# Four-layer graph network on one core: in the last edge pass the target rows are gathered with an addition into the source rows' tile, instead of being added on VectorE

## The chip, the cores and the metric

The kernel runs on one core of a Trainium2 chip, in float32. The metric is the device time of one execution in microseconds (us), as the median of several runs; lower is better.

## What is computed

There are 50,000 nodes and 50,000 edges, which are sorted by target node. Four message-passing layers follow one another, each with a residual and a layer norm. A node's row has 160 numbers: 64 scalars and 32 vectors of three components. The change is in layer 3, whose core is this (shortened):

```python
src, dst = edge_index
msg_s = (s_n @ Ws_src)[src] + (s_n @ Ws_dst)[dst]          # rows of two tables, added
msg_v = einsum(v_n, Wv_src)[src] + einsum(v_n, Wv_dst)[dst]
w1 = rbf @ W_rbf
m1_s, m1_v = _cg_tp(msg_s, msg_v, y0, y1, w1[...])         # first tensor product
a = leaky_relu(m1_s @ W_alpha); a = sum(a * alpha_dot)     # logits, softmax over the edges of a target
val_s, val_v = sigmoid(m1_s @ Ws_val), (m1_v @ Wv_val) * gate
m2_s, m2_v = _cg_tp(val_s, val_v, y0, y1, w2[...])         # second tensor product
agg = segment_sum(alpha * heads(m2_s @ Ws_vlin, m2_v @ Wv_vlin), dst)
```

## The kernel before

The kernel is one program of nine passes: a preparation, and then an edge pass and a node pass for each layer. Between passes all engines meet at a barrier. The node pass of layer 2 leaves two tables in HBM, `table_a` (what an edge takes from its source node) and `table_c` (what it takes from its target node), each with 160 numbers per node.

The edge pass of layer 3 is `edges_layer3`. It handles T = 98 steps of 512 edges; a step is a tile of 128 partitions with SUB = 4 edges on each. Every engine has its own loop over the steps, written with `rolled(engine, T, stages, period)`: each stage is a function and a lag, so that in iteration s the stage works on step s minus its lag; `period` steps stand in one body of the loop. The engines are held together by semaphores alone. What each does for a step:

- SyncE (the SP queue) loads the edge indices (`load_index`), the edge features, a mask and the selection matrix, and stores results.
- GpSimd (POOL) gathers. `EdgeCommon.gather` issues eight indirect DMAs for a step, for each of the four edges of a partition one from `table_a` into tile `l3_e_g0` and one from `table_c` into tile `l3_e_g1` (L393). The profile writes both as `l_e_g`. There are two tiles of each (`deep=2`), so the gathers of step t wait until VectorE has read those of step t-2 (signal `rows`).
- VectorE (DVE) adds the two tiles into `rows` (L2049, in `open_rows`), forms products of its vector part with the edge's direction (L2052 to L2056), and later, in `make_first`, the first message (L2061 to L2076, signal `messages`). Between the two it does the stages of earlier steps: logits (L2080 to L2090), the opened values (L2096 to L2113), the weighting (L2141 to L2149), two scans (L2119, L2124) and the second message (L2130 to L2135). The order in one step is that of the list in the call of `rolled(dve, ...)`, so that `make_second` and `make_first` stand side by side: L2130, L2133, L2135, L2061, L2063, L2065 follow one another without a wait for another engine.
- TensorE (PE) makes the edge weights from the features (L1813, signal `w`, which L2069 waits for), turns each message tile (L1821) and multiplies it (L1840 to L1842, L1850 to L1852), and sums over edges of a target (L1860). L1893 is the turning of the maxima, the first matmul of a step's body.
- ScalarE (ACT) copies each turned tile out of PSUM (L1927), takes the values (L1995 to L1997), makes part of the second message (L1968 to L1976) and takes the sums (L425).

TensorE turns the next second message only after `messages` of the step that VectorE has just finished (L1870). At the end of an edge pass of the layers before, `add_rest` (L457) issues four indirect DMAs that add rows of SBUF to rows of HBM; the same place in layer 3 (L1792) has the same four DMAs without the addition.

Of the kernel before, what the change touches and what calls it, by code (L numbers as in the profile page):

```python
# [21 lines left out]
ALU = mybir.AluOpType  # L22
# [3 lines left out]
P = 128  # L26
SUB = 4
STEP = P * SUB
NS, NV = 64, 32
D = NS + 3 * NV  # L30
# [18 lines left out]
def reach(eng, sem, count):  # L49

    if isinstance(count, int) and count <= 0:
        return
    eng.wait_ge(sem, count)


def reach_gate(eng, sem, count, gate):

    if isinstance(count, int) and count <= 0:
        return
    eng.wait_ge(sem, count)  # L60
    eng.sem_inc(gate, 1)


def dma_count(t, p, each, period=2):

    if isinstance(t, int):
        return each * (t // period + 1) if t >= 0 else 0
    return (t - p) * (each // period) + each


def rolled(eng, steps, stages, period=2):

    deep = max(sum(stage[1:]) for stage in stages)
    head = max(deep + 1, period)
    while (steps - head) % period:
        head += 1

    def one(s, k, base):  # L80
        for f, lag, *also in stages:
            t = s + k - lag
            if isinstance(t, int) and not 0 <= t < steps + sum(also):
                continue
            f(t, (base + k - lag) % period)

    for s in range(head):
        one(0, s, 0)
    with eng.Fori(head, steps - period + 1, period) as i:
        for k in range(period):  # L90
            one(i, k, head)
    for s in range(deep):
        one(steps, s, steps)
# [1579 lines left out]
def edges_layer3(pr):  # L1673
# [8 lines left out]
    with ExitStack() as ctx:  # L1682
        sig = Signals(nc, ctx)
        sb = lambda n, shape, dt=F32: ctx.enter_context(nc.sbuf_tensor(f"l3_{n}", shape, dt))
        ps = lambda n, shape: ctx.enter_context(nc.psum_tensor(f"l3_{n}", shape, F32))
        two = lambda n, shape: [sb(f"{n}{p}", shape) for p in range(2)]
        width, lanes, ends = D + HEADS, SUB * HEADS, 2 * SUB
        ec = EdgeCommon(pr, ctx, sig, [(pr.table_a, 0), (pr.table_c, 2)], pr.sums[3], "rows", banks=1, sel_from_memory=True)
        half = STEP // 2
        feat = two("feat", [P, half])  # L1690
        rows, opened = sb("rows", [P, SUB, D]), sb("opened", [P, SUB, 3, NV])
        msg1, msg2 = two("msg1_", [P, SUB, 3 * P]), two("msg2_", [P, SUB, 3 * P])
        ve, c1, c2 = (two(n, [P, SUB, 3, NV]) for n in ("ve", "c1_", "c2_"))
        dot, crossed = two("dot", [P, SUB, NV]), sb("crossed", [P, SUB, 3, NV])
# [85 lines left out]
        @block.gpsimd  # L1780
        def _(pool):
            w_zero(pool)
            for m in (msg1, msg2):
                for p in range(2):
                    pool.memset(m[p][:, :, :], 0.0).then_inc(sig["msg_zeroed"], 1)
            for p in range(2):
                pool.memset(feat[p][:, :], 0.0).then_inc(sig["msg_zeroed"], 1)
            pool.memset(half_col[:, :], 0.5).then_inc(sig["msg_zeroed"], 1)
            rolled(pool, T, [(lambda t, p: ec.gather(pool, t, p), 0)], 4)
            pool.wait_ge(sig["rest_added"], 1)  # L1790
            for j in range(SUB):
                pool.indirect_dma_start(  # L1792
                    out=ec.sums, out_offset=bass.IndirectOffsetOnAxis(ap=pr.open_rows[:, j:j + 1], axis=0),
                    in_=ec.rest[:, j, :], in_offset=None,
                ).then_inc(sig["joined"], 16)
            pool.wait_ge(sig["joined"], 16 * SUB)
# [216 lines left out]
        def _(dve):  # L2013
# [29 lines left out]
                return e4[:, :, k:k + n].unsqueeze(3).to_broadcast([P, SUB, n, NV])  # L2043

            def open_rows(t, p):
                a, b = ec.rows_in[0][p], ec.rows_in[1][p]
                ec.gathered(dve, t, p)
                reach(dve, sig["messages"], t)
                dve.tensor_tensor(rows[:, :, :], a[:, :, :], b[:, :, :], ALU.add).then_inc(sig["rows"], 1)  # L2049
                v = rows[:, :, NS:D].rearrange("p j (i c) -> p j i c", i=3)  # L2050
                reach(dve, sig["rows"], t + 1)
                dve.tensor_tensor(ve[0][:, :, :, :], v, e_of(t, 1, 3), ALU.mult).then_inc(sig["ve1"], 1)  # L2052
                dve.tensor_tensor(c1[0][:, :, 0:2, :], v[:, :, 1:3, :], e_of(t, 3, 2), ALU.mult)
                dve.tensor_tensor(c1[0][:, :, 2:3, :], v[:, :, 0:1, :], e_of(t, 2, 1), ALU.mult)
                dve.tensor_tensor(c2[0][:, :, 0:1, :], v[:, :, 2:3, :], e_of(t, 2, 1), ALU.mult)
                dve.tensor_tensor(c2[0][:, :, 1:3, :], v[:, :, 0:2, :], e_of(t, 3, 2), ALU.mult).then_inc(sig["crosses1"], 1)  # L2056

            def make_first(t, p):
                m, v = msg1[p], rows[:, :, NS:D].rearrange("p j (i c) -> p j i c", i=3)
                reach(dve, sig["ve1"], t + 1)  # L2060
                dve.tensor_tensor(dot[0][:, :, :], ve[0][:, :, 0, :], ve[0][:, :, 1, :], ALU.add).then_inc(sig["dot1"], 1)  # L2061
                reach(dve, sig["crosses1"], t + 1)
                dve.tensor_tensor(crossed[:, :, :, :], c1[0][:, :, :, :], c2[0][:, :, :, :], ALU.subtract).then_inc(sig["crossed"], 1)  # L2063
                reach(dve, sig["dot1"], 2 * t + 1)
                dve.tensor_tensor(dot[0][:, :, :], dot[0][:, :, :], ve[0][:, :, 2, :], ALU.add).then_inc(sig["dot1"], 1)  # L2065

                reach(dve, sig["w"], t + 1)
                reach(dve, sig["mapped"], tiles_before_first(t - 2) + SUB)
                dve.tensor_tensor(m[:, :, :].rearrange("p j (b c) -> p j b c", b=6)[:, :, 0:6:5, :],  # L2069
                                  wh_ps[:, :, 0:2 * NS].rearrange("p j (b c) -> p j b c", b=2),  # L2070
                                  rows[:, :, 0:NS].unsqueeze(2).to_broadcast([P, SUB, 2, NS]), ALU.mult)
                dve.tensor_tensor(scaled(m), wh_ps[:, :, 128:160].unsqueeze(2).to_broadcast([P, SUB, 3, NV]), v, ALU.mult)
                reach(dve, sig["crossed"], t + 1)
                dve.tensor_tensor(cross(m), wh_ps[:, :, 192:224].unsqueeze(2).to_broadcast([P, SUB, 3, NV]), crossed[:, :, :, :], ALU.mult)
                reach(dve, sig["dot1"], 2 * t + 2)
                dve.tensor_tensor(m[:, :, NS:96], wh_ps[:, :, 160:192], dot[0][:, :, :], ALU.mult).then_inc(sig["messages"], 1)  # L2076

            def make_logits(t, p):
                reach(dve, sig["relu"], t + 1)
                dve.tensor_tensor(dotted[:, :, :], relu[p][:, :, :], dots[:, :].unsqueeze(1).to_broadcast([P, SUB, NS]),  # L2080
                                  ALU.mult).then_inc(sig["dotted"], 1)
                reach(dve, sig["dotted"], t + 1)
                dve.tensor_reduce(total[:, :, :], by_head(dotted[:, :, :]), AXX, ALU.add).then_inc(sig["total"], 1)
                reach(dve, sig["total"], t + 1)
                dve.tensor_tensor(logits[p][:, :, :], total[:, :, :], values[p][:, :, 0:HEADS], ALU.add).then_inc(sig["logits"], 1)

            def subtract_top(t, p):
                reach(dve, sig["top_turned"], t + 1)
                reach(dve, sig["ex"], t)
                dve.tensor_tensor(below[:, :, :], logits[p][:, :, :],  # L2090
                                  small_ps[:, P:P + lanes].rearrange("p (j h) -> p j h", j=SUB), ALU.subtract).then_inc(sig["below"], 1)
# [23 lines left out]
            def maxima(t, p):  # L2115

                reach(dve, sig["logits_turned"], t + 1)
                reach(dve, sig[f"mask_loaded{p}"], dma_count(t, p, 16))
                dve.tensor_tensor_scan(out=running[:, ::-1], data0=mask[p][:, P:0:-1], data1=small_ps[0:lanes, 0:P][:, ::-1],  # L2119
                                       initial=-BIG, op0=ALU.min, op1=ALU.max).then_inc(sig["running"], 1)  # L2120
                reach(dve, sig["running"], t + 1)
                reach(dve, sig["top_turned"], t - 1)
                reach(dve, sig["sides"], t - 1)
                dve.tensor_tensor_scan(out=top[p][:, :], data0=mask[p][:, 0:P], data1=running[:, :], initial=-BIG,  # L2124
                                       op0=ALU.min, op1=ALU.max).then_inc(sig["top"], 1)
# [11 lines left out]
            def weigh(t, p):  # L2137
# [12 lines left out]
                                  ex_of_vectors[:, :, :].rearrange("p (j h) k -> p j (h k)", j=SUB).unsqueeze(2).to_broadcast(  # L2150
                                      [P, SUB, 3, NV]), ALU.mult).then_inc(sig["weighted"], 1)

            rolled(dve, T, [(open_rows, 1), (make_logits, 3), (subtract_top, 4), (open_values, 3), (weigh, 4), (maxima, 3), (make_second, 3),
                            (make_first, 1)])

            flat = lambda x: x.rearrange("h t s -> h (t s)")
            dve.wait_ge(sig["end_tops"], 1)
# [153 lines left out]
```

## Time and profile before

| | |
|---|---|
| median of 3 runs | 6394.97 us (6389.43 to 6422.47) |
| the profiled execution: its own time | 6393.3 us |
| its span | 6391.5 us |
| edge pass of layer 3 in it (first gather to the last opened rows) | 4480.01 to 5783.25 us |
| busy share of the whole span | PE 75%, DVE 76%, ACT 60%, POOL 63% |

The device time is 1.8 us over the span. The shares are means over nine passes with different limits; the rows further down are of the one pass that is changed. Busy time leaves out register, branch and semaphore instructions and the issuing of DMAs by SyncE and ScalarE. An indirect DMA's row on POOL shows the time in which GpSimd writes its descriptors, not the transfer.

### The profile page before, as it was taken

The page shows a single profiled execution, that of the slowest core. Times are in us where ns is not written, and L with a number is a line of the kernel's source. Part 1 is how long each engine was busy: PE and PEld are TensorE (multiplying, and loading weights), DVE is VectorE, ACT ScalarE, POOL GpSimd, SP SyncE. Part 2 cuts the span into 40 slices and gives each one's busy share as a digit, 9 for nine tenths or more (in the row PEclk, how much of TensorE's full clock was granted, in tenths as well). Part 3 has the DMA queues.
Part 4 walks back from the last instruction along what each step waited for, and adds up shares of the span by engine and source line. Part 5 has one row for each costly group of instructions (what it writes and reads, how often), then busy time and mean ns, then how long its engine had stood idle before and what let it go on. Part 6 is the DMA issues. An engine that isn't in the chain of part 4 may idle for free. (4 is left out here: it accounts for less than half of the span.)

```text
span 6391.5 us, 143840 instructions
## 1 busy us (share of the span) xinstructions
PE 4789.8 (75%) x33666; PEld 4305.5 (67%) x33666; DVE 4864.4 (76%) x16917; ACT 3843.5 (60%) x10104; POOL 4055.8 (63%) x4009
## 2 busy tenths in 40 slices
PE   3444999944446887899899956665788888886777
PEld 3333888844445776899788845565677777775777
DVE  2112888859996776677677759997899999995887
ACT  0001555548885554799755539997566777664555
POOL 5776555547765665677566646664766666662776
PEclk6555999965658999899999988988899999997776
DMA  7765666658885665688665548997333333332776
GB/s 148 123 117 120 195 195 193 197 152 235 235 234 145 167 168 139 179 228 230 183 167 168 166 112 254 266 262 208 91 100 100 100 100 100 99 101 73 196 196 180
DMA packets 858859, 1057.60 MB, mean 165 GB/s; under 512 B 245652, under 2 KB 559862, under 8 KB 858656
## 3 DMA queue, kind: packets, MB, share of 16 engines
q1 hardware_dynamic: 647008, 700.82, 38.2%
q0 software_dynamic: 183552, 298.16, 20.3%
q10 hardware_dynamic: 28224, 57.82, 2.7%
q8 instruction: 24, 0.39, 0.0%
q14 instruction: 51, 0.42, 0.0%
HBM read 632.09 MB, written 424.17 MB: 165 GB/s over the span
## 5 line engine op out<-in xcount | busy, mean ns | idle before, releaser
L490 POOL DMA_INDIRECT n_s_rows<-sums,n_s_idx x1568 | 1599.8, 1020 | 648.4 <-issue 444.3
L393 POOL DMA_INDIRECT l_e_g<-table_a,l_e_gidx x1176 | 1177.8, 1002 | 805.1 <-DMA l_e_gidx<-in_edge_index 298.6
L425 ACT ACTIVATE l_e_out<-l_e_sums 128x192 f32<-128x192 f32 (+3 forms) x1568 | 484.7, 309 | 247.1 <-PE l_e_sums L688 133.5
L680 PE MATMUL l_m_ps<-l_w,l_turned 128*128 128x96 f32 (+2 forms) x3920 | 543.5, 270 | 0.1
L393 POOL DMA_INDIRECT l_e_g<-table_c,l_e_gidx x392 | 457.0, 1166 | 131.2 <-issue 131.2
L728 ACT ACTIVATE l_turned<-l_turn_ps 128x384 f32<-128x384 f32 (+1 forms) x784 | 335.0, 437 | 338.8 <-PE l_turn_ps L673 330.1
L680 PEld LDWEIGHTS l_m_ps<-l_w,l_turned 128*128 128x128 f32 x3920 | 525.9, 192 | 16.4 <-ACT l_turned L728 15.8
L1927 ACT ACTIVATE l_turned<-l_turn_ps 128x384 f32<-128x384 f32 x784 | 368.1, 482 | 275.6 <-PE l_turn_ps L1821 272.7
L393 POOL DMA_INDIRECT l_e_g<-table_x,l_e_gidx x392 | 392.4, 1001 | 171.8 <-issue 116.5
L211 POOL DMA_INDIRECT first<-first_rows,first_idx x392 | 381.1, 972 | 148.6 <-issue 137.0
L1110 PE MATMUL n_acc_a<-n_w,n_xa 128*128 128x160 f32 x784 | 227.8, 467 | 330.0 <-DMA n_xb<-in_xT_narrow 325.5
L1821 PE MATMUL l_turn_ps<-ident,l_msg 128*128 128x128 f32 x2352 | 393.4, 284 | 64.8 <-DVE l_msg L2076 29.0
L267 PE MATMUL p_acc_a<-p_w,p_xa 128*128 128x128 f32 x784 | 195.8, 430 | 318.7 <-DMA p_xb<-in_xT_narrow 313.3
L1110 PEld LDWEIGHTS n_acc_a<-n_w,n_xa 128*128 128x128 f32 x784 | 192.6, 310 | 355.2 <-issue 355.2
L267 PEld LDWEIGHTS p_acc_a<-p_w,p_xa 128*128 128x128 f32 x784 | 171.9, 323 | 340.9 <-issue 340.9
L688 PE MATMUL l_e_sums<-l_mapped,l_e_sel 128*128 128x192 f32 (+1 forms) x1568 | 396.5, 334 | 5.9 <-DVE l_mapped L779 3.5
L317 DVE TENSOR_TENSOR p_h<-p_acc_a,attr 128x512 f32<-128x512 f32 x98 | 67.8, 692 | 426.9 <-PE p_acc_b L268 287.3
L716 ACT ACT_TABLE_LOAD x2 | 2.6, 1283 | 618.9 <-PE l_hid_ps L656 618.9
L673 PE MATMUL l_turn_ps<-ident,l_tp_msg 128*128 128x128 f32 x1960 | 358.0, 285 | 19.2 <-DVE l_mapped L779 9.8
L1821 PEld LDWEIGHTS l_turn_ps<-ident,l_msg 128*128 128x128 f32 x2352 | 264.1, 149 | 123.7 <-issue 107.5
L1010 ACT ACTIVATE n_x<-n_z,n_norm_bias,n_norm_scale 128x160 f32<-128x160 f32 x784 | 341.5, 509 | 0.3 <-DVE n_norm_bias L1003 0.3
L1048 PE MATMUL n_f<-n_w,n_turn_wide 128*128 128x192 f32 x784 | 237.1, 389 | 130.1 <-ACT n_turn_last L1041 130.1
(282 smaller groups left out, 16199.1 us busy)
## 6 DMA issues: line engine op xcount, KB each, us to landing
l_e_drow<-in_dst_rows SPq DMA_DIRECT2D x294, 257.0 KB
table_x<-n_x SPq DMA_DIRECT2D x196, 320.0 KB, 4.1
n_x<-table_x SPq DMA_DIRECT2D x196, 320.0 KB
table_a<-n_f SPq DMA_DIRECT2D x196, 320.0 KB
sums<-l_e_out SPq DMA_DIRECT2D x98, 384.0 KB
sums<-l_e_out SPq DMA_DIRECT2D x98, 328.0 KB
sums<-l_e_out SPq DMA_DIRECT2D x98, 324.0 KB
table_a<-p_h ACTq DMA_DIRECT2D x98, 320.0 KB
```

What stands on the lines that cost most here:

```text
L211: pool.indirect_dma_start(out=pr.first, out_offset=bass.IndirectOffsetOnAxis(ap=first_idx[p][:, k:k + 1], axis=0), in_=first_rows[p][:, k: ...
L267: pe.matmul(acc_a[p][:, j, :], xa[p][:, j * P:(j + 1) * P], w[:, 0:P], start=True, stop=True)
L393: pool.indirect_dma_start(out=self.rows_in[k][p][:, j, 0:D], out_offset=None, in_=table, in_offset=bass.IndirectOffsetOnAxis(ap=self.gathe ...
L425: act.activation(self.out[p][:, j, 0:self.width], self.o_ps[k % 2][:, 0:self.width], ACT.Copy).then_inc(self.sig["out_ready"], 1)
L490: pool.indirect_dma_start(out=self.rows[p][:, j, :], out_offset=None, in_=self.sums, in_offset=bass.IndirectOffsetOnAxis(ap=self.idx[p][:, ...
L673: mm = pe.transpose(turn_ps[k % 2][:, q * P:(q + 1) * P], tp.msg[p][:, j, q * P:(q + 1) * P], pr.ident[:, :])
L680: mm = pe.matmul(m_ps[:, j, cuts[q]:cuts[q + 1]], turned[k % 2][:, q * P:(q + 1) * P], w[:, c_m + cuts[q]:c_m + cuts[q + 1]], start=True, ...
L688: pe.matmul(ec.o_ps[k % 2][:, 0:width], ec.sel[p][:, j, :], mapped[p][:, j, :], start=True, stop=True).then_inc(sig["summed"], 1)
L1010: ins = act.activation(out[:, j, :], z[:, j, :], ACT.Identity, bias=self.bias[q][:, j:j + 1], scale=self.scale[q][:, j:j + 1])
L1110: pe.matmul(acc_a[p][:, j, 0:D], xa[p][:, j * P:(j + 1) * P], w[:, 0:D], start=True, stop=True)
L1821: mm = pe.transpose(turn_ps[k % 2][:, q * P:(q + 1) * P], msg[:, j, q * P:(q + 1) * P], pr.ident[:, :])
L1927: act.activation(turned[k % 2][:, :], turn_ps[k % 2][:, 0:3 * P], ACT.Copy).then_inc(sig["turn_taken"], 1)
```

## The change

The two tables are no longer gathered into two tiles. The tile `l3_e_g0` exists four times (`deep=4`), `l3_e_g1` and `rows` are gone. GpSimd gathers the source rows of step t from `table_a`, and then, one step later in its loop (lag 1), gathers the target rows of step t-1 from `table_c` into the same tile with `compute_op=ALU.add`, so that the DMA adds them to what is there (L1797 of the changed kernel). Before these it waits for the four plain gathers of that step. VectorE waits for the signal `added` in place of `gathered` and reads the gathered tile itself. The tile is free again only when `make_first` has read it: gathers and index loads wait for `messages` of step t-4 in place of `rows` of step t-2 or t-4. VectorE's loop now has four steps in a body, for the four tiles; its other stages are the same.

```diff
-        ec = EdgeCommon(pr, ctx, sig, [(pr.table_a, 0), (pr.table_c, 2)], pr.sums[3], "rows", banks=1, sel_from_memory=True)
+        ec = EdgeCommon(pr, ctx, sig, [(pr.table_a, 0)], pr.sums[3], "messages", banks=1, sel_from_memory=True, deep=4)
+        added = [f"added{p}" for p in range(4)]
...
-        rows, opened = sb("rows", [P, SUB, D]), sb("opened", [P, SUB, 3, NV])
+        opened = sb("opened", [P, SUB, 3, NV])
...
-            rolled(pool, T, [(lambda t, p: ec.gather(pool, t, p), 0)], 4)
+
+            def add_second(t, p):
+                reach_gate(pool, sig[f"gathered{p}"], dma_count(t, p, 16 * SUB, 4), sig["pool_gate"])
+                for j in reversed(range(SUB)):
+                    pool.indirect_dma_start(
+                        out=ec.rows_in[0][p][:, j, 0:D], out_offset=None, in_=pr.table_c,
+                        in_offset=bass.IndirectOffsetOnAxis(ap=ec.gather_idx[p][:, 2 * SUB + j:2 * SUB + j + 1], axis=0),
+                        compute_op=ALU.add,
+                    ).then_inc(sig[f"added{p}"], 16)
+
+            rolled(pool, T, [(lambda t, p: ec.gather(pool, t, p), 0), (add_second, 1)], 4)
...
             def open_rows(t, p):
-                a, b = ec.rows_in[0][p], ec.rows_in[1][p]
-                ec.gathered(dve, t, p)
+                reach(dve, sig[f"added{p}"], dma_count(t, p, 16 * SUB, 4))
                 reach(dve, sig["messages"], t)
-                dve.tensor_tensor(rows[:, :, :], a[:, :, :], b[:, :, :], ALU.add).then_inc(sig["rows"], 1)
-                v = rows[:, :, NS:D].rearrange("p j (i c) -> p j i c", i=3)
-                reach(dve, sig["rows"], t + 1)
+                v = ec.rows_in[0][p][:, :, NS:D].rearrange("p j (i c) -> p j i c", i=3)
...
-                m, v = msg1[p], rows[:, :, NS:D].rearrange("p j (i c) -> p j i c", i=3)
+                m, rows = msg1[p % 2], ec.rows_in[0][p]
+                v = rows[:, :, NS:D].rearrange("p j (i c) -> p j i c", i=3)
```

On GpSimd, in the body of its loop in layer 3, these eight DMAs of one step stood in a row (`l3_e_gidx2` holds the step's indices):

```order
L393 DMA l3_e_g0_0<-table_a,l3_e_gidx2 128x160
L393 DMA l3_e_g1_0<-table_c,l3_e_gidx2 128x160
L393 DMA l3_e_g0_0<-table_a,l3_e_gidx2 128x160
L393 DMA l3_e_g1_0<-table_c,l3_e_gidx2 128x160
L393 DMA l3_e_g0_0<-table_a,l3_e_gidx2 128x160
L393 DMA l3_e_g1_0<-table_c,l3_e_gidx2 128x160
```

At the same place the changed kernel has, for each iteration, four plain gathers of one step and then four adding ones of the step before:

```order
L393 DMA l3_e_g0_2<-table_a,l3_e_gidx2 128x160 x4
L60 ISA
L1797 DMA l3_e_g0_1<-table_c,l3_e_gidx1 128x160 x4
L393 DMA l3_e_g0_3<-table_a,l3_e_gidx3 128x160 x4
L1797 DMA l3_e_g0_2<-table_c,l3_e_gidx2 128x160 x4
```

The number of DMAs is the same, eight for each step; four of them are now of the adding kind, and the last one that a step needs is an adding one.

On VectorE, where the first message of one step ends and the rows of the next are opened, the kernel before has:

```order
L2076 TENSOR_TENSOR l3_msg1_1<-l3_wh_ps,l3_dot0 128x4x32
L53 ISA
L2049 TENSOR_TENSOR l3_rows<-l3_e_g0_0,l3_e_g1_0 128x640
L53 REGISTER_ALU
L2052 ISA
L2052 TENSOR_TENSOR l3_ve0<-l3_rows,edge4 128x384
```

The changed kernel has there:

```order
L2088 TENSOR_TENSOR l3_msg1_1<-l3_wh_ps,l3_dot0 128x4x32
L2063 ISA
L2063 TENSOR_TENSOR l3_ve0<-l3_e_g0_2,edge4 128x384
L2064 ISA
L2064 TENSOR_TENSOR l3_c1_0<-l3_e_g0_2,edge4 128x4x64
```

The addition over 640 numbers a partition is gone, and nothing else of a step has moved.

## Rows read from the trace of the kernel before

**Rows 1.** The page, part 1: busy us, share of the span and instructions.

```profile
PE 4789.8 (75%) x33666; PEld 4305.5 (67%) x33666; DVE 4864.4 (76%) x16917; ACT 3843.5 (60%) x10104; POOL 4055.8 (63%) x4009
```

**Rows 2.** Busy us of the engines in layer 3's edge pass, TensorE clock, DMA.

```profile
4480.00:5790.00 1310.00, 1125.37 (x8601) 987.24 (x8601) 1243.17 (x3278) 893.13 (x2762) 850.51 (x784) 0.99 0.37 98
```

**Rows 3.** Tile `l_e_g`, 4600 to 5700 us: ns min/median/max, first and last start.

```profile
L2049 DVE TENSOR_TENSOR l_rows<-l_e_g x82: 824/826/827, 4605.3 to 5689.6; 128x640 f32<-128x640 f32 x82
```

**Rows 4.** Waits, 4600 to 5700 us: total us, times, longest us.

```profile
POOL l_e_g L393 <- DVE l_rows L2049: 199.1, 76, 2.8
...
ACT l_turned L1927 <- PE l_turn_ps L1821: 174.7, 246, 1.0
...
PE l_a_ps L1840 <- ACT l_turned L1927: 95.4, 165, 0.8
...
PE l_turn_ps L1821 <- DVE l_msg L2076: 11.7, 58, 0.3
```

**Rows 5.** Timeline of DVE, 5200 to 5227 us: start, duration, instruction.

```profile
5204.11 0.25 DVE L2130 TENSOR_TENSOR l_dot<-l_ve 128x128 f32<-128x128 f32 x1
...
5207.74 0.83 DVE L2049 TENSOR_TENSOR l_rows<-l_e_g 128x640 f32<-128x640 f32 x1
5208.73 0.56 DVE L2052 TENSOR_TENSOR l_ve<-l_rows,edge 128x384 f32<-128x384 f32 x1 [0.17 <-DVE l_rows L2049]
...
5217.44 0.25 DVE L2130 TENSOR_TENSOR l_dot<-l_ve 128x128 f32<-128x128 f32 x1
...
5219.17 0.67 DVE L2069 TENSOR_TENSOR l_msg<-l_wh_ps,l_rows 128x512 f32<-128x512 f32 x1
```

**Rows 6.** Timeline of PE, 5200 to 5227 and 5494 to 5521 us.

```profile
5207.45 0.23 PE L1893 MATMUL l_small_ps<-ident,l_top 16*128 16x16 f32 x1
...
5208.70 0.54 PE L1821 MATMUL l_turn_ps<-ident,l_msg 128*128 128x128 f32 x3 [0.28 <-issue]
...
5503.42 0.54 PE L1821 MATMUL l_turn_ps<-ident,l_msg 128*128 128x128 f32 x3 [0.55 <-ACT l_values L1997]
...
5508.30 0.87 PE L1821 MATMUL l_turn_ps<-ident,l_msg 128*128 128x128 f32 x6
...
5515.41 0.23 PE L1893 MATMUL l_small_ps<-ident,l_top 16*128 16x16 f32 x1
```

**Rows 7.** Groups of POOL, 4480 to 5800 us: busy us, mean ns, idle before.

```profile
L393 POOL DMA_INDIRECT l_e_g<-table_c,l_e_gidx x392 | 457.0, 1166 | 131.2 <-issue 131.2
L393 POOL DMA_INDIRECT l_e_g<-table_a,l_e_gidx x392 | 393.5, 1004 | 324.9 <-DVE l_rows L2049 213.1 <-issue 94.1 <-DMA l_e_gidx<-in_edge_index 17.6
```

**Rows 8.** Line L457, the adding scatter of 98 partitions.

```profile
L457 POOL DMA_INDIRECT sums<-l_e_rest,open_rows x12: 1502/1531/1583, 1329.5 to 3785.7; - x12
...
DMA to landing us min/median/max: 3.3/3.3/3.4
```

**Rows 9.** Line L1792, the same scatter without the addition.

```profile
L1792 POOL DMA_INDIRECT sums<-l_e_rest,open_rows x4: 945/954/979, 5852.6 to 5856.6; - x4
...
DMA to landing us min/median/max: 2.3/2.4/2.4
```

**Rows 10.** Timeline of POOL, 5200 to 5227 us, and one row from 5400.

```profile
5203.61 0.95 POOL L393 DMA_INDIRECT l_e_g<-table_a,l_e_gidx  x1 [0.30 <-issue]
5204.86 1.87 POOL L393 DMA_INDIRECT l_e_g<-table_c,l_e_gidx  x1 [0.30 <-issue]
...
5212.75 1.29 POOL L393 DMA_INDIRECT l_e_g<-table_c,l_e_gidx  x1 [2.26 <-issue]
...
5218.18 1.88 POOL L393 DMA_INDIRECT l_e_g<-table_c,l_e_gidx  x1 [0.30 <-issue]
...
5400.22 1.30 POOL L393 DMA_INDIRECT l_e_g<-table_c,l_e_gidx  x1 [2.25 <-issue]
```

**Rows 11.** Timeline of POOL, the first and a later gather of the pass.

```profile
4480.01 0.95 POOL L393 DMA_INDIRECT l_e_g<-table_a,l_e_gidx  x1 [17.65 <-DMA l_e_gidx<-in_edge_index]
...
4489.81 0.95 POOL L393 DMA_INDIRECT l_e_g<-table_c,l_e_gidx  x1 [0.30 <-issue]
...
4499.91 0.95 POOL L393 DMA_INDIRECT l_e_g<-table_c,l_e_gidx  x1 [0.30 <-issue]
```

**Rows 12.** Timeline of DVE, 4490 to 4560 us: the first two openings.

```profile
4492.31 0.87 DVE L2049 TENSOR_TENSOR l_rows<-l_e_g 128x640 f32<-128x640 f32 x1 [9.17 <-DMA l_e_g<-table_c,l_e_gidx]
...
4503.55 0.83 DVE L2049 TENSOR_TENSOR l_rows<-l_e_g 128x640 f32<-128x640 f32 x1 [5.99 <-DMA l_e_g<-table_c,l_e_gidx]
```

More of the change, by code:

```diff
@@ L1687, in edges_layer3 @@
         width, lanes, ends = D + HEADS, SUB * HEADS, 2 * SUB
-        ec = EdgeCommon(pr, ctx, sig, [(pr.table_a, 0), (pr.table_c, 2)], pr.sums[3], "rows", banks=1, sel_from_memory=True)
+        ec = EdgeCommon(pr, ctx, sig, [(pr.table_a, 0)], pr.sums[3], "messages", banks=1, sel_from_memory=True, deep=4)
+        added = [f"added{p}" for p in range(4)]
+        for n in added:
+            sig[n] = pr.lasting.enter_context(nc.semaphore(f"l3_{n}"))
+            sig.kept.append(n)
         half = STEP // 2
         feat = two("feat", [P, half])
-        rows, opened = sb("rows", [P, SUB, D]), sb("opened", [P, SUB, 3, NV])
+        opened = sb("opened", [P, SUB, 3, NV])
         msg1, msg2 = two("msg1_", [P, SUB, 3 * P]), two("msg2_", [P, SUB, 3 * P])
@@ L2151, in weigh @@
                                       [P, SUB, 3, NV]), ALU.mult).then_inc(sig["weighted"], 1)
-            rolled(dve, T, [(open_rows, 1), (make_logits, 3), (subtract_top, 4), (open_values, 3), (weigh, 4), (maxima, 3), (make_second, 3),
-                            (make_first, 1)])
+            rolled(dve, T, [(open_rows, 1), (lambda t, p: make_logits(t, p % 2), 3), (lambda t, p: subtract_top(t, p % 2), 4),
+                            (lambda t, p: open_values(t, p % 2), 3), (lambda t, p: weigh(t, p % 2), 4), (lambda t, p: maxima(t, p % 2), 3),
+                            (lambda t, p: make_second(t, p % 2), 3), (make_first, 1)], 4)
             flat = lambda x: x.rearrange("h t s -> h (t s)")
```

## The prediction, as it was put on record

> **What bounds the kernel now.** The page gives no bound for the change: VectorE is busy for 76% of the span, TensorE for 75% [rows 1]. The change touches one pass alone, so I read that pass. Its busy times by stage show VectorE at 1243.17 of 1310 us, TensorE at 1125.37, GpSimd at 850.51, and the DMA engines at 0.37 [rows 2]. The reader is to see there one engine at 95% and the transfers far from any limit.
>
> The pace comes from the opening of the rows: 82 of them between 4605.3 and 5689.6 us [rows 3], which is 1084.3 / 81 = 13.39 us a step. The waits between engines come next [rows 4]. VectorE is in none of them as the one that waits. GpSimd waits for VectorE's addition, 199.1 us in 82 steps, 2.43 us a step: it has that much slack. TensorE and ScalarE wait for one another, and hardly for VectorE: 11.7 us in all. That is the second thing to see. TensorE has no wait for VectorE of any size, though VectorE never stops; so the loop of TensorE and ScalarE must by itself be nearly as long as VectorE's. I work that out below, since it caps any gain.
>
> **What VectorE saves.** Gone is L2049, 826 ns [rows 3]. From its start to that of L2052, which has to wait for its result, pass 5208.73 - 5207.74 = 0.99 us [rows 5]. The wait for `messages` ahead of it stays and now falls on L2052. So VectorE's own step falls from 13.39 to 12.40 us, and 98 steps would give 97 us if nothing else were in the way.
>
> **What TensorE allows.** The shortest stretches of TensorE's body that the trace shows, one behind the other [rows 6]: L1893 to the second turning, 5208.70 - 5207.45 = 1.25; from there to the turning of the next first message, 5508.30 - 5503.42 = 4.88; from there to the next L1893, 5515.41 - 5508.30 = 7.11. Their sum is 13.24 us. In all three the waits are for ScalarE, which itself waits for TensorE, and no earlier message shortens them. VectorE is tied to this loop both ways (L2069 needs L1813's weights, TensorE's turning needs L2076). The pass can therefore not go below 13.24 us a step, which is 0.15 x 98 = 15 us of the 97. This is the reason why I don't expect a gain.
>
> **What GpSimd pays.** Its own step now: busy 457.0 + 393.5 = 850.5 us, idle put down to issue 131.2 + 94.1 = 225.3 us [rows 7], together 1075.8 / 98 = 10.98 us, of which 8 x 1.25 = 10.0 are eight starts at their usual distance (5204.86 - 5203.61 [rows 10]). The trace has no gather with an addition. The nearest row is the scatter with one: 1531 ns [rows 8] against 954 ns for the same scatter without [rows 9], which is 0.58 us more on GpSimd. It writes 98 partitions and not 128; taken as proportional, 0.58 x 128 / 98 = 0.75. The floor is nothing more at all. The plain gather of 128 partitions takes 0.95, no more than the plain scatter of 98, so I take the additional time as fixed: 0.58. GpSimd's step becomes 10.98 + 4 x 0.58 = 13.30 us (10.98 with the floor, 14.0 with the proportional price). Its slack of 2.43 us is gone. The waits for the plain gathers in the new stage cost nothing, since at least four other DMAs, 5 us, lie between the last of them and the first adding one, and they land some 1.5 us after the end of their issue (4492.31 - 4490.76 [rows 11, 12]).
>
> **What the extra 0.98 us in GpSimd's step is.** Once a step one DMA takes 1.87 or 1.88 us instead of 0.95 [rows 10]. Both such DMAs begin in the stretch in which VectorE runs L2130 to L2065, six operations with both inputs in SBUF and no wait for another engine between them: 1.73 us from 5217.44 to 5219.17, and a step earlier as much from 5204.11 [rows 5]. Both end 0.9 us behind the stretch, as if begun at its end. The DMA that was begun at 5203.61, before the stretch, was not lengthened. The Trainium skill, page "SBUF — State Buffer", says in its section "Who interferes with whom" that a VectorE instruction with two SBUF inputs contends with a GpSimd instruction that reads SBUF, and that the second to come is blocked fully. The trace agrees for this stretch, with 1.88 against 0.95 us; but it is the start of the DMA alone that is blocked, and operations that read the edge tile as their second input hardly do it. By the rule alone, every opening and closing operation would block, and removing L2049 would hand GpSimd 0.83 us a step; the rows show GpSimd waiting at that time anyway, so I count nothing.
>
> This lock matters more than before. Measured from L2052, the stretch begins at 8.71 us (5217.44 - 5208.73) and ends at 10.44 (5219.17 - 5208.73) [rows 5]. If GpSimd is the last to be ready, L2052 starts when the fourth adding DMA has landed: after its issue ends, 1.5 us as above for a plain one, plus what the addition costs in flight, (3.3 - 1.53) - (2.4 - 0.95) = 0.3 [rows 8, 9], so 1.9 us. GpSimd meanwhile begins the next step 0.30 after that end; its fourth adding DMA is due at 5.0 + 3 x 1.83 = 10.5 us, and the stretch lies at 1.9 - 0.3 + 8.71 = 10.3 to 12.0. It is caught. Then a closed loop sets the pace, opening, stretch, last adding DMA, landing, opening: 10.44 + 1.53 + 1.9 = 13.87 us, and 14.0 with the holes of GpSimd, 2.26 us at 5212.75 and 2.25 at 5400.22 [rows 10], fourteen steps later, so 0.16 us a step. If the landing takes over some 2.2 us, as in the second opening of the pass, 4503.55 - 4500.86 = 2.69 [rows 11, 12], the DMA slips in ahead of the stretch, GpSimd gets ahead and the pace falls back to 13.3.
>
> **The sum.** Before, L2052 of the last step began at 5783.25 + 0.99 = 5784.2. After: 4480.0 (first gather [rows 11]) + 5.0 (four plain gathers ahead) + 98 steps + 1.9. With 13.30 that is 5790, +6 us; with 14.0 it is 5859, +75 us. I choose the middle, 13.65 us, because the landings of the trace lie on both sides of the point that decides: 5824.6, +40 us. What follows the last opening is unchanged. Against the profiled execution's own 6393.3 us that gives 6433.7; the median of the runs is 1.7 us above that execution, so I say 6435 us.
>
> Costed at nothing: VectorE's larger loop body (the body of TensorE has four steps already, and VectorE would have 0.9 us a step of cover); the DMA engines, at a share of 0.37 [rows 2]; the later release of the tiles (index loads wait for `messages` of step t-4, done before SyncE comes to them, and four tiles cover it). Without VectorE's cover a body's loop edge is below 0.2 us.
>
> **The rivals.**
> - *GpSimd paces, between the two states* (my forecast): 13.45 to 13.85 us a step, 6415 to 6455 us. For it: both sums above. Chance 0.42.
> - *Nothing to measure.* The adding DMA slips past the stretch nearly always, or costs less than 0.58; TensorE's 13.24 or GpSimd's 13.30 holds. With 13.24 to 13.45: 6393 to 6415 us. For it: a lock that pushes GpSimd back only when it is ahead is steady. Against it: each hole of 2.26 us resets it. Chance 0.37.
> - *The closed loop in every step, or a dearer addition.* From 13.85 (the loop) to 14.4 (the loop with 0.75 for an addition, and a slower landing): 6455 to 6510 us. For it: all numbers of the loop are fixed but the landing. Chance 0.17.
> - *Faster.* An adding gather into SBUF costs GpSimd nothing more, and TensorE's loop shrinks once VectorE is earlier. VectorE's 12.40 us then bound: 98 x 0.99 = 97 us less, some 6 us later start: 6304 us; half of it 6350. It decides if TensorE's 13.24 is no floor. Against it: rows 6 show waits for ScalarE alone. Chance 0.04.
>
> **How the numbers follow.** A measurement of this kernel tells about 0.5%, 32 us, from no change, so slower means above 6427. The third case is slower, and about 0.32 of the first's 0.42; the second and the rest of the first are the same: slower 0.49, same 0.47, faster 0.04. The range cuts off the faster case, the lowest part of the second and the upper half of the third: 6395 to 6480.
>
> **What the changed profile would show.** L1797's mean on POOL: near 1.53 us, or up to 0.4 more with what the lock adds; at 0.95 the price is wrong. GpSimd's waits for VectorE gone or small, VectorE waiting for `l_e_g` at L2063 of the changed kernel, and the spacing of these between 13.3 and 14.0 us. In the closed loop the fourth adding DMA shows some 3 us in most steps and the others 1.5. If instead VectorE waits at L2081 for TensorE's L1813, TensorE is the floor. If neither waits and the spacing is 12.4, my cap was wrong.

## The result: slower by 1.3%, and the profile after

The changed kernel takes 6481.4 us (median of 4 runs, 6473.3 to 6488.8), the kernel before 6393.8 us (median of 4 runs beside it, 6389.4 to 6422.5). The ratio is 1.0132, 95% interval 1.0115 to 1.0150. I had forecast 6435 us with a range up to 6480, and the median lies 1.4 us above that range.

The profiled execution took 6473.3 us, 80.0 more than the profiled one of before. All of it is lost in layer 3's edge pass. From the first gather to the last opening the pass took 4480.0 to 5784.2 us before, 1304.2 us, and takes 4472.8 to 5856.9 now, 1384.1 us. Of these 79.9 us, 73.2 lie between the first opening and the last one, and 6.8 ahead of the first opening, where a second set of plain gathers now stands. (That the pass began 7.2 us earlier in this execution is due to the passes before it, which are the same code.) Its busy times, in the columns of [rows 2], to 5880 us since the pass is longer:

```profile
4480.00:5880.00 1400.00, 1153.58 (x8702) 1000.54 (x8703) 1160.78 (x3208) 908.43 (x2802) 1133.19 (x779) 0.98 0.46 92
```

VectorE has fallen from 95% to 83% of the stretch, GpSimd has risen from 65% to 81%, and now no engine is above 83%. A pass in which nothing is full, and which yet got longer, is to be read as a chain of waits. The opening of the rows is L2063 now. The views of tile `l_e_g`, from 4600 to 5700 us (ns min/median/max, first and last start):

```profile
L393 POOL DMA_INDIRECT l_e_g<-table_a,l_e_gidx x312: 942/975/1122, 4600.2 to 5691.6; - x156
L1797 POOL DMA_INDIRECT l_e_g<-table_c,l_e_gidx x312: 1544/1658/2931, 4605.3 to 5698.6; - x156
L2063 DVE TENSOR_TENSOR l_ve<-l_e_g,edge x78: 557/559/560, 4602.0 to 5689.6; 128x384 f32<-128x384 f32 x78
```

78 openings lie 1087.6 / 77 = 14.12 us apart, against 13.39 [rows 3]. The addition costs GpSimd 1544 - 942 = 0.60 us at the least, for 128 partitions. The waits of the same stretch, where [rows 4] had GpSimd waiting for VectorE:

```profile
DVE l_ve L2063 <- DMA l_e_g<-table_c,l_e_gidx: 142.7, 78, 2.0
...
POOL l_e_g L393 <- issue: 95.2, 312, 0.3
POOL l_e_g L1797 <- issue: 92.0, 302, 0.3
...
PE l_turn_ps L1835 <- DVE l_msg L2088: 3.5, 19, 0.2
```

The roles have changed over: VectorE waits for the sums in every step, 1.83 us each time, and GpSimd waits for nobody. Its longest idle time in this stretch is 0.3 us, so the holes of 2.26 us of [rows 10] are gone. One step on GpSimd, in full (start, duration, instruction, idle before it):

```profile
5207.51 1.01 POOL L393 DMA_INDIRECT l_e_g<-table_a,l_e_gidx  x1 [0.30 <-issue]
5208.82 0.97 POOL L393 DMA_INDIRECT l_e_g<-table_a,l_e_gidx  x1 [0.30 <-issue]
5210.10 0.95 POOL L393 DMA_INDIRECT l_e_g<-table_a,l_e_gidx  x1 [0.30 <-issue]
5211.35 0.95 POOL L393 DMA_INDIRECT l_e_g<-table_a,l_e_gidx  x1 [0.30 <-issue]
5212.60 1.95 POOL L1797 DMA_INDIRECT l_e_g<-table_c,l_e_gidx  x1 [0.30 <-issue]
5214.86 1.57 POOL L1797 DMA_INDIRECT l_e_g<-table_c,l_e_gidx  x1 [0.30 <-issue]
5216.73 1.54 POOL L1797 DMA_INDIRECT l_e_g<-table_c,l_e_gidx  x1 [0.30 <-issue]
5218.58 2.72 POOL L1797 DMA_INDIRECT l_e_g<-table_c,l_e_gidx  x1 [0.30 <-issue]
```

And VectorE over the same time, which answers to [rows 5]:

```profile
5209.32 0.56 DVE L2063 TENSOR_TENSOR l_ve<-l_e_g,edge 128x384 f32<-128x384 f32 x1 [1.80 <-DMA l_e_g<-table_c,l_e_gidx]
...
5212.54 0.56 DVE L2111 TENSOR_TENSOR l_e_s<-l_values,l_e_s 128x384 f32<-128x384 f32 x1
...
5218.08 0.25 DVE L2142 TENSOR_TENSOR l_dot<-l_ve 128x128 f32<-128x128 f32 x1
...
5219.81 0.67 DVE L2081 TENSOR_TENSOR l_msg<-l_wh_ps,l_e_g 128x512 f32<-128x512 f32 x1
...
5223.38 0.56 DVE L2063 TENSOR_TENSOR l_ve<-l_e_g,edge 128x384 f32<-128x384 f32 x1 [1.77 <-DMA l_e_g<-table_c,l_e_gidx]
```

Put side by side, these rows are the closed loop of the prediction. VectorE opens at 5209.32 and comes to the six operations with two inputs in SBUF at 5218.08. GpSimd's fourth adding gather falls due at 5218.58, inside them; it ends at 5221.30, which is 1.49 us (the time of an unhindered one is 1.54) behind the end of the stretch, which I take as the start of the next operation at 5219.81. Its rows have landed 2.08 us later, and only then can VectorE open again, at 5223.38. The terms are 10.49 + 1.49 + 2.08 = 14.06 us.

GpSimd's side of the same step can be added up too. Four plain starts at 1.25 us and four adding ones at 1.54 + 0.30 = 1.84 make 12.4 us. What the eight DMAs take beyond their shortest times is 1.7 us a step in the mean, of which the fourth adding gather has most (1.18 us in the step shown, 2.72 - 1.54). That is 14.1 us with no idle time left over. A second, smaller hold is in the rows as well. The first adding gather, begun at 5212.60, takes 1.95 us, so its own 1.54 us began near 5213.01. VectorE's L2111, an addition with both inputs in SBUF, was running from 5212.54 to 5213.10.

### The profile page after: what moved, and what is told of

It is laid out like the page before. It is cut to its first block and busy times, and to the rows that moved or that the text cites. A ratio compares the mean times of both kernels' runs of the same rounds, so it can differ in the third digit from the quotient of the medians.

```text
span 6471.5 us, 143469 instructions
## 1 busy us (share of the span) xinstructions
PE 4804.8 (74%) x33666; PEld 4305.2 (67%) x33666; DVE 4767.5 (74%) x16819; ACT 3845.4 (59%) x10104; POOL 4351.9 (67%) x4009
## 3 DMA queue, kind: packets, MB, share of 16 engines
q0 software_dynamic: 221184, 298.16, 22.4%
## 5 line engine op out<-in xcount | busy, mean ns | idle before, releaser
L1797 POOL DMA_INDIRECT l_e_g<-table_c,l_e_gidx x392 | 751.8, 1918 | 119.4 <-issue 115.8
```

Of the source, the lines that this page charges most:

```text
L1797: pool.indirect_dma_start(out=ec.rows_in[0][p][:, j, 0:D], out_offset=None, in_=pr.table_c, in_offset=bass.IndirectOffsetOnAxis(ap=ec.gath ...
```

## The experiments

Theory A is this loop. Theory B, its rival, says that GpSimd simply has too much work in a step. Both fit the trace of the changed kernel, so it takes interventions to separate them. Each kernel is the changed kernel with one edit and was timed beside the kernel before: the first four on one chip, where the kernel before had a median of 6410.6 us, the last three on another, where it had 6397.7.

**`spread_stretch`: the unbroken stretch is cut apart, with the same work.** The first message's three operations move to the end of `open_rows`, and the second message's ahead of `weigh` and `maxima`.

```diff
             def open_rows(t, p):
...
+                reach(dve, sig["ve1"], t + 1)
+                dve.tensor_tensor(dot[0]..., ve[0][:, :, 0, :], ve[0][:, :, 1, :], ALU.add)
...
             def make_first(t, p):
...
-                (open_values, 3), (weigh, 4), (maxima, 3), (make_second, 3), (make_first, 1)
+                (open_values, 3), (make_second, 3), (weigh, 4), (maxima, 3), (make_first, 1)
```

> The changed kernel, but VectorE's six operations on two SBUF inputs no longer stand side by side: the three of the first message (crossed, dot) follow the opening products at once, and the three of the second message come ahead of the weighting and the scans. Nothing is left out, no instruction added. Theory A, the closed loop (opening, stretch of six, last adding DMA blocked until its end, landing, opening): at the time when the fourth adding DMA is due, some 9 us after the opening, there is no stretch, so the loop is cut; the step falls from 14.12 us to what GpSimd's own DMAs take, 4 x 1.25 + 4 x 1.84 = 12.4 plus two short blocks of up to 0.5, or to TensorE's 13.24: 13.2 to 13.4 us, time 6390 to 6415 us. Theory B, adding DMAs are simply dear and GpSimd is full: its busy and issue time stay at 14 us a step wherever the stretch stands, time 6465 to 6490.

Measured: 6421.2 us, ratio 1.0017 (0.9997 to 1.0037). The time is 6 us above A's range, which had been set from runs on a chip where the kernel before took 6394 us and not 6411; the step lies in A's range. Within the interval the whole loss is gone, though no operation was taken away. The tile's views and the waits, 4600 to 5700 us:

```profile
L2063 DVE TENSOR_TENSOR l_ve<-l_e_g,edge x82: 557/558/560, 4610.8 to 5686.6; 128x384 f32<-128x384 f32 x82
```

```profile
DVE l_msg L2080 <- PE l_wh_ps L1827: 58.2, 83, 0.8
```

The step is 1075.8 / 81 = 13.28 us. VectorE no longer waits for the sums at all, but 0.70 us a step for TensorE's weights. GpSimd's DMAs are held here for 0.9 us a step in the mean instead of 1.7, by one or two operations at a time: the 82 gathers that started inside L2063 were held for 0.27 us in the median, the 82 that started inside L2073 for 0.41, and no adding gather took over 2 us. One of them, with the operation that runs at its start:

```profile
5208.44 0.56 DVE L2063 TENSOR_TENSOR l_ve<-l_e_g,edge 128x384 f32<-128x384 f32 x1 [0.17 <-DVE l_msg L2087]
```

```profile
5208.70 1.75 POOL L1797 DMA_INDIRECT l_e_g<-table_c,l_e_gidx  x1 [0.30 <-issue]
```

Theory B, by which the same DMAs on the same engine would take as long as before, falls here.

**`plain_second`: the target rows' gather without the addition.** This kernel leaves out the addition of the target rows (they replace the source rows), and has no addition on VectorE either.

```diff
                         in_offset=bass.IndirectOffsetOnAxis(...),
-                        compute_op=ALU.add,
                     ).then_inc(sig[f"added{p}"], 16)
```

> The changed kernel with the addition left out of the second gather, so that the target rows overwrite the source rows (the sum of the two is not formed). All else stays: four tiles, the order, the waits. It prices the addition alone and tests the cap. Theory A: the DMAs of the second gather fall to about 0.95 us plus blocks, GpSimd's step to some 11 us, GpSimd gets ahead, and TensorE and ScalarE's loop bounds with 13.24 us: VectorE waits at L2081 for L1813; time 6385 to 6400 us. If there is no such floor, VectorE's 12.4 us bound and the time is some 6300 to 6310. If the four tiles or the later release cost the time, it stays near 6480.

Measured: 6413.9 us, ratio 0.9995 (0.9978 to 1.0013), step (5693.1 - 4602.9) / 82 = 13.30 us. The time lies 14 us above A's range, on the slower chip.

```profile
L1797 POOL DMA_INDIRECT l_e_g<-table_c,l_e_gidx x332: 942/948/1317, 4602.8 to 5696.8; - x166
...
L2062 DVE TENSOR_TENSOR l_ve<-l_e_g,edge x83: 557/558/560, 4602.9 to 5693.1; 128x384 f32<-128x384 f32 x83
```

```profile
POOL l_e_g L393 <- DMA l_e_gidx<-in_edge_index: 158.8, 78, 3.4
...
DVE l_msg L2080 <- PE l_wh_ps L1826: 49.8, 83, 0.7
```

GpSimd is idle here for 158.8 / 78 = 2.0 us in nearly every step and VectorE has lost its addition, and yet the step stays at 13.30. This is the cap of TensorE and ScalarE, shown with everything else out of its way. The 0.99 us that VectorE saves is thus worth 0.1 us a step. The same line took 1544 ns at the least with the addition and 942 without, on the same rows.

**`lag_two`: the adding gathers one step later.**

```diff
-            rolled(pool, T, [(lambda t, p: ec.gather(pool, t, p), 0), (add_second, 1)], 4)
+            rolled(pool, T, [(lambda t, p: ec.gather(pool, t, p), 0), (add_second, 2)], 4)
```

> The changed kernel with the adding gathers two steps behind the plain ones instead of one. Nothing is left out. Rival C: the opening waits for the DMAs because they are issued too late, and issuing them at another distance would help. Theory A: in the steady state the order on GpSimd is the same, four plain and four adding, and the loop through the last adding DMA is the same, so the step stays 14.1 us; the pass begins one set of plain gathers, 5 us, later: 6475 to 6495 us. Rival C gives 6400 to 6440.

Measured: 6924.6 us, ratio 1.0768 (1.0725 to 1.0811). Neither theory's number holds, and the expectation failed by over 400 us. The mean step is 18.65 us (short ones of 15 and long ones of 22 us in turn), and two engines wait long, both for DMAs:

```profile
POOL l_e_g L393 <- DMA l_e_gidx<-in_edge_index: 286.9, 46, 10.0
DVE l_ve L2063 <- DMA l_e_g<-table_c,l_e_gidx: 276.1, 38, 9.6
```

Four tiles were enough for a lag of one, not of two. The sums of step t-2 stand behind the plain gathers of step t on GpSimd. Those need the indices of step t, whose load may start only once the messages of step t-4 are made, and stands behind feature loads in SyncE's queue. In the trace the opening at 5203.23 leads to the end of the messages at 5218.10 (14.87 us), the index load at 5220.76 (2.66), the start of the plain gathers at 5225.20 (4.44), the end of the adding ones at 5239.28 (14.08) and an opening at 5241.22 (1.94): 38.0 us for two steps. With a lag of one the same chain is spread over three. The run says nothing on A against B; it shows what the lag and the number of tiles have to do with each other.

**`fifth_gather`: a fifth plain gather in each step, into a spare tile.**

```diff
+            def gather_and_spare(t, p):
+                ec.gather(pool, t, p)
+                pool.indirect_dma_start(out=spare[p][:, 0:D], out_offset=None, in_=pr.table_a, ...)
...
-            rolled(pool, T, [(lambda t, p: ec.gather(pool, t, p), 0), (add_second, 1)], 4)
+            rolled(pool, T, [(gather_and_spare, 0), (add_second, 1)], 4)
```

> The changed kernel with a fifth plain gather a step, into a tile of its own that nobody reads: 98 more DMAs of 0.95 us and 0.30 between them. Theory B, a full GpSimd: 98 x 1.25 = 122 us more, time 6600. Theory A, the closed loop: the fourth adding DMA is due 1.25 us later, at 12.2 us of GpSimd's step, where the stretch ends at 12.3, so it is blocked for almost nothing and the step stays at 14.1 to 14.3 us: 6480 to 6505 us.

Measured: 6616.7 us, ratio 1.0303 (1.0251 to 1.0354), a mean step of 15.22 us. Theory B's number is the nearer one, and A's range is missed by over 100 us. But the steps are not of one length: of the 97 from opening to opening, 44 are below 14.5 us, 20 lie between 14.5 and 15.5, and 33 above, up to 18.3 us. Two neighbours of different kinds:

```profile
5226.10 1.54 POOL L1805 DMA_INDIRECT l_e_g<-table_c,l_e_gidx  x1 [0.30 <-issue]
5227.95 1.87 POOL L1805 DMA_INDIRECT l_e_g<-table_c,l_e_gidx  x1 [0.30 <-issue]
5230.13 1.01 POOL L393 DMA_INDIRECT l_e_g<-table_a,l_e_gidx  x1 [0.30 <-issue]
...
5240.58 3.23 POOL L1805 DMA_INDIRECT l_e_g<-table_c,l_e_gidx  x1 [0.30 <-issue]
5244.12 1.54 POOL L1805 DMA_INDIRECT l_e_g<-table_c,l_e_gidx  x1 [0.30 <-issue]
```

```profile
5226.60 0.25 DVE L2150 TENSOR_TENSOR l_dot<-l_ve 128x128 f32<-128x128 f32 x1
...
5240.59 0.25 DVE L2150 TENSOR_TENSOR l_dot<-l_ve 128x128 f32<-128x128 f32 x1
```

In the first the third adding gather begins half a microsecond ahead of the stretch, and the fourth, which begins near its end, is held for 0.33 us; that step takes 14.12 us on GpSimd (5216.01 to 5230.13), nine DMAs. In the next the third gather falls due at 5240.58 just as the stretch begins (5240.59), is held for all of it, and the fourth still has to follow: 15.84 us. So A's lock is at work here with one more gather behind the held one: the third or the fourth adding gather takes over 2.3 us in 51 of the 98 steps. My number for A was wrong because I had not asked which gather would be caught. Taken alone this run does not tell A from B.

**`longer_stretch`: two more operations inside the stretch.** The crossed difference is formed three times, twice into spare tiles.

```diff
                 reach(dve, sig["crosses1"], t + 1)
+                dve.tensor_tensor(spare1[:, :, :, :], c1[0][:, :, :, :], c2[0][:, :, :, :], ALU.subtract)
+                dve.tensor_tensor(spare2[:, :, :, :], c1[0][:, :, :, :], c2[0][:, :, :, :], ALU.subtract)
                 dve.tensor_tensor(crossed[:, :, :, :], c1[0][:, :, :, :], c2[0][:, :, :, :], ALU.subtract)...
```

> The changed kernel, in which VectorE forms the crossed differences three times instead of once, twice more into spare tiles that nobody reads; the two extra operations have the same two on-chip inputs and stand inside the unbroken stretch of such operations ahead of the messages (0.47 us from start to start each in the changed kernel's trace, together 0.94 us). In the changed kernel VectorE idles 1.8 us in every step, for the sums. Theory A (the closed loop: the fourth adding gather cannot start until the stretch ends, and the next opening waits for its landing): the wait stays at about 1.8 us and the whole step grows by 0.94 us, from 14.12 to 15.06 us; over some 97 steps about 90 us, 6570 us, ratio to the kernel before 1.027. Theory B (GpSimd has too much work in a step, and VectorE only waits for it): the extra work goes into VectorE's idle time, the wait falls to about 0.9 us, the step stays at 14.12 us and the time near 6480 us, ratio 1.013.

Measured: 6575.2 us, ratio 1.0273 (1.0255 to 1.0290), which is A's number; the step is (5685.8 - 4609.2) / 72 = 14.95 us. The waits, 4600 to 5700 us:

```profile
DVE l_ve L2064 <- DMA l_e_g<-table_c,l_e_gidx: 125.6, 71, 3.0
```

The wait is still 1.77 us in 71 of 73 openings, so the extra work did not go into VectorE's idle time. The fourth adding gather, and the openings around it:

```profile
5217.19 3.66 POOL L1798 DMA_INDIRECT l_e_g<-table_c,l_e_gidx  x1 [0.30 <-issue]
```

```profile
5207.94 0.56 DVE L2064 TENSOR_TENSOR l_ve<-l_e_g,edge 128x384 f32<-128x384 f32 x1 [1.66 <-DMA l_e_g<-table_c,l_e_gidx]
...
5219.36 0.67 DVE L2084 TENSOR_TENSOR l_msg<-l_wh_ps,l_e_g 128x512 f32<-128x512 f32 x1
...
5222.85 0.56 DVE L2064 TENSOR_TENSOR l_ve<-l_e_g,edge 128x384 f32<-128x384 f32 x1 [1.70 <-DMA l_e_g<-table_c,l_e_gidx]
```

The gather takes 3.66 us instead of 2.72, 0.94 more, and that is the length of the two operations. Its end is again 1.49 us behind the stretch's end (5220.85 against 5219.36). The loop is 11.42 + 1.49 + 2.00 = 14.91 us.

**`same_work_elsewhere`: the control.** Two operations of the same shape, placed among the messages, behind the stretch.

```diff
                 reach(dve, sig["crossed"], t + 1)
+                dve.tensor_tensor(spare1[:, :, :, :], wh_ps[:, :, 192:224]..., crossed[:, :, :, :], ALU.mult)
+                dve.tensor_tensor(spare2[:, :, :, :], wh_ps[:, :, 192:224]..., crossed[:, :, :, :], ALU.mult)
                 dve.tensor_tensor(cross(m), wh_ps[:, :, 192:224]..., crossed[:, :, :, :], ALU.mult)
```

> The control for longer_stretch: the changed kernel with two extra operations of the same shape on VectorE (0.47 us each), which read the weights from PSUM and stand among the messages, behind the end of the stretch. Theory A: the fourth adding gather starts in the same place of the loop as in the changed kernel, so the step stays at 14.12 us, the wait for the sums shrinks from 1.8 to about 0.9 us, and the time stays near 6480 us, ratio 1.013. Theory B says the same. Theory C (VectorE's work in a step sets the step, wherever it stands): step 15.06 us, about 6570 us, as for longer_stretch. A time under 6470 us would fit none of the three.

Measured: 6490.3 us, ratio 1.0126 (1.0093 to 1.0159), the same as the changed kernel. The waits:

```profile
DVE l_ve L2064 <- DMA l_e_g<-table_c,l_e_gidx: 68.3, 77, 1.2
```

Here the extra work does go into the idle time, 0.89 us a step instead of 1.83. The same amount of work on the same engine costs 85 us in one place and nothing measurable in another (6575.2 against 6490.3 on the same chip). VectorE's total is not what counts (theory C), but what stands between the opening and the release of the fourth gather. The two pairs of operations differ in their operands too, since the control's read PSUM and have one input in SBUF; no run put two-SBUF-input work behind the stretch.

**`first_only`: only the first message's half of the stretch is moved.** As in `spread_stretch`, without the change in the order of the stages.

```diff
             def open_rows(t, p):
...
+                reach(dve, sig["ve1"], t + 1)
+                dve.tensor_tensor(dot[0]..., ve[0][:, :, 0, :], ve[0][:, :, 1, :], ALU.add)
+                reach(dve, sig["crosses1"], t + 1)
+                dve.tensor_tensor(crossed..., c1[0]..., c2[0]..., ALU.subtract)
+                reach(dve, sig["dot1"], 2 * t + 1)
+                dve.tensor_tensor(dot[0]..., dot[0]..., ve[0][:, :, 2, :], ALU.add)
```

> The changed kernel, in which only the first-message half of the stretch (three operations, about 0.87 us) is moved, to just behind the opening products; the second-message half (three operations, 0.86 us) stays where it was and now ends at the point where the whole stretch ended before, some 10.5 us into VectorE's step. Theory A (only the start of a gather is held back, and the closed loop forms when the fourth adding gather is due inside the stretch before the messages): the loop from the opening to the end of the stretch is as long as before, so a fourth gather that is due inside the shorter stretch is still held to the same end, but the hold is at most 0.86 us instead of 1.7 us; the step lies between that of spread_stretch (13.28 us) and that of the changed kernel (14.12 us), near 14.1 us if the gather still becomes due inside the shorter stretch in every step, near 13.5 us if it mostly becomes due before it. Theory B (GpSimd's total work): one hold is exchanged for two shorter ones, step 14.1 us and 6480 us. Time by A 6430 to 6480 us.

Measured: 6415.3 us, ratio 1.0025 (1.0016 to 1.0035); in the profiled execution a step of (5695.3 - 4604.2) / 82 = 13.31 us, with one wait for the sums among 83 openings. The time is 15 us below A's range, and the step below its 13.5. I had left it open whether the gather would still be caught, and the rows decide it:

```profile
5216.51 0.56 DVE L2063 TENSOR_TENSOR l_ve<-l_e_g,edge 128x384 f32<-128x384 f32 x1 [0.23 <-DVE l_msg L2087]
...
5224.82 0.56 DVE L2160 TENSOR_TENSOR l_weighted<-l_e_h,l_ex_of_vectors 128x384 f32<-128x384 f32 x1
...
5226.07 0.25 DVE L2141 TENSOR_TENSOR l_dot<-l_ve 128x128 f32<-128x128 f32 x1
```

```profile
5224.91 1.89 POOL L1797 DMA_INDIRECT l_e_g<-table_c,l_e_gidx  x1 [0.30 <-issue]
```

The remaining half of the stretch begins 9.56 us behind the opening. In the changed kernel the fourth gather fell due 9.26 us behind it (5218.58 - 5209.32), and the stretch began at 8.76. Moving the stretch's beginning back by 0.8 us was enough for the gather to slip ahead; two early steps still show it held, and after them GpSimd stays ahead.

`spread_stretch` and `first_only` are the best of the versions with the addition in the gather, and neither beats the kernel before: both intervals rule out a gain over 0.03%. `first_only` is even shown slower, by 0.25%, which is too small to matter.

## Why the prediction was wrong

**What VectorE saves: right, and worth next to nothing.** I had 12.40 us for VectorE's own step; the measured one less its wait is 14.12 - 1.83 = 12.29. Where nothing else stood in the way (`plain_second`), the step fell by 0.1 us.

**TensorE's cap: right.** I worked out 13.24 us a step; `plain_second` shows 13.30 and `spread_stretch` 13.28.

**The addition's price on GpSimd: right, 0.58 forecast, 0.60 measured.** The fixed price was nearer than one proportional to the partitions (0.75).

**GpSimd's own step of 13.30 us: too high.** It was built on the 10.98 us of the kernel before, which already held the 0.9 us for which one DMA was blocked. GpSimd's DMAs alone need 12.4 us, and `fifth_gather` agrees: nine of them take 14.12 us in a step with little held, so eight would take 12.9. In the changed kernel GpSimd alone is not the bound.

**The closed loop: its mechanism and its size were right.** I had 10.44 + 1.53 + 1.9 = 13.87 us; the trace has 10.49 + 1.49 + 2.08 = 14.06, and 14.12 in the mean over 77 steps. The size that was off is the landing, 2.08 instead of 1.9 us. The holes, for which I had added 0.16, did not occur.

**The step that failed is the choice after it:** "I choose the middle, 13.65 us, because the landings of the trace lie on both sides of the point that decides", and with it the 0.17 for the loop in every step. Two things were wrong in it.

First, the deciding point was misplaced. By my own terms it was a landing of 10.5 + 0.3 - 8.71 = 2.1 us, and not the 2.2 that I wrote. And the 10.5 us at which I let the fourth adding gather fall due put every hold outside the stretch at nothing, since I had read from the rows that operations with the edge tile as second input hardly block. That was a misreading: nearly all gathers of that trace that met such an operation began in its first 0.05 us or its last 0.2 us, and one begun 0.05 us into L2109, at 5561.43, took 0.38 us longer than usual. The gather falls due at 5218.58 - 5207.51 = 11.07 us into GpSimd's step. Of the difference 0.41 is the first adding gather, which L2111 holds (1.95 us instead of 1.54), and the rest small holds of others. The stretch begins at 10.57. So the gather is caught by a margin of 0.50 us; a landing would have to take 2.6 us for it to escape, and it takes 2.1. In the step before, L2122 holds the second adding gather instead (1.76 us), and the margin is 0.29 us (5204.28 against 5203.99). The trace shows these two kinds of step in turn, 39 of each, and the gather is caught in both.

Second, I averaged over two states. Where the gather is caught by a margin, it is caught in each step: all 78 openings wait here, and in `spread_stretch` none does. (`fifth_gather` goes to and fro; in one step of it a gather falls due within 0.01 us of the stretch's beginning.) The mean of 13.65 us is the step of no kernel here.

With 14.12 us in the sum, 4480.0 + 5.0 + 98 x 14.12 + 2.1 = 5870.9, I would have said 6393.3 + (5870.9 - 5784.2) + 1.7 = 6482 us. The last opening came at 5856.9, 14.0 us sooner: 7.2 because the pass itself began at 4472.8, and 6.8 because the first steps are shorter (12.6, 12.6, 13.6 and 13.8 us).

**"A lock that pushes GpSimd back only when it is ahead is steady": half of it.** The state in which GpSimd is ahead exists and is steady. In `spread_stretch` the fourth adding gather ends 5.3 us ahead of the opening in step after step (5.1 us at the least from the 13th on), and GpSimd, whose DMAs need 12.4 us, keeps a step of 13.3 without idling over 0.32 us, so the short holds take up the difference. What I missed is that the state in which GpSimd is late is just as steady. The long hold delays the next opening, and with it the next stretch by as much, so the gather is late again. The changed kernel was caught in its fifth step, and all 78 steps of the stretch read here are held.

## What to carry to other kernels

When work moves from the busiest engine to another, first look for the second-longest loop beside the one relieved: here it left 0.1 of 0.99 us. Then ask whether the moved work closes a loop through a hold that was harmless while the other engine had slack. If it does, work out the due time of the held instruction within the loop, and forecast one state or the other with its own number, not a value between them. A pair of runs, the same extra work inside and outside the suspected stretch, tells such a loop from a full engine at once.

## What the runs showed of the hardware

The start of an indirect DMA on GpSimd was held while VectorE ran an operation with two SBUF inputs. An adding gather that began during such an operation took as long as if its own 1.54 us had started 0.08 to 0.12 us before the recorded end of that operation. It was so for all 39 that began in L2111 and all 39 that began in L2122 of the changed kernel, and for all 82 in L2063 of `spread_stretch`; the last two read the edge tile, broadcast, as their second input, so a broadcast input does not lift the hold. The 78 plain gathers that began in the changed kernel's L2095, a reduction with one input, with up to 0.41 us of it left, took their usual time (at most 0.02 us more). In the series of six the hold lasted to the end of the series: 2.72 us for one that ended 1.23 us after the due time, and 3.66 us for one that ended 2.17 us after it. Only the start was held. A DMA of `fifth_gather` that began 0.5 us ahead of the stretch was not lengthened (1.54 us at 5226.10, stretch from 5226.60). This agrees with the Trainium skill, page "SBUF — State Buffer", section "Who interferes with whom", by which a VectorE instruction with two SBUF inputs contends with a GpSimd instruction that reads SBUF.

The number of DMA packets of the software queue rose from 183,552 to 221,184, by 37,632, which is 96 for each of the 392 adding gathers. In `plain_second`, without the addition, it is 183,552 again. The next opening came 2.1 us after the end of an adding gather that it waited for, and 1.5 us after a plain one's (5223.38 - 5221.30, and 4492.31 - 4490.76 in [rows 11] and [rows 12]).

What stays open: why a gather is let in between two operations of a series that reads the edge tile (L2122 and L2123) and not between two of the six, and why the holes of 2.26 us on GpSimd, every fourteenth step in the kernel before, vanished.
